# Edge layer of a graph network: another order of work on all engines, and wider VectorE products

## The chip, the cores and the metric

The kernel runs on one core of a Trainium2 chip. A core has five engines that follow their own instruction streams and meet only at semaphores: TensorE (PE in the profile; PEld are its weight loads), VectorE (DVE), ScalarE (ACT), GpSimd (POOL) and SyncE (SP), which here only issues DMAs. The metric is the device time of one execution in microseconds (us). A name with q behind it (POOLq, SPq) is an engine's instruction queue.

## The reference

Two graph layers over 12,500 nodes with 32 features and 212,500 edges, sorted by destination. The first is an attention layer, the second an equivariant edge layer. The change touches the second only; for each edge it computes (cut):

```python
xs, xd = (x[edge_src], x[edge_dst])
s1 = jnp.concatenate([xs[:, :8], xd[:, :8]], axis=1)                       # 16 scalars
v1 = jnp.concatenate([xs[:, 8:].reshape(E, 8, 3), xd[:, 8:].reshape(E, 8, 3)], axis=1)
w = _mlp(emb, fc1_w1, fc1_w2)                                              # 512 weights per edge
vdot1 = jnp.einsum('euk,ek->eu', v1, sh1) / SQRT3
s_t = a1 * (jnp.einsum('eu,euw->ew', s1, Wss) + jnp.einsum('eu,euw->ew', vdot1, Wvv))
v_t = a1 * (jnp.einsum('eu,euw->ew', s1, Wsv)[:, :, None] * sh1[:, None, :] + jnp.einsum('euk,euw->ewk', v1, Wvs))
w2 = _mlp(emb, fc2_w1, fc2_w2)                                             # 384 weights per edge
...                                                                        # the same with s_t, v_t and w2
edge_out = jnp.concatenate([jnp.tanh(scal), (vecs * jnp.tanh(gates)[:, :, None]).reshape(E, 24)], axis=1)
return jax.ops.segment_sum(edge_out * norm[:, None], edge_dst, num_segments=num_nodes)
```

`sh1` is the edge's direction. Every edge has weights of its own, so the sums over u are products element by element, followed by a sum.

## The kernel before

**Tiling.** The function `edge_layer` handles edges in tiles of 128 (one edge per partition), T = 8 tiles to a batch, 208 batches. Each engine runs a `body` once per batch; four bodies stand in one turn of a loop (RING = 4). In body i the engines work on several batches at once. In names, net 0 is the first layer and net 1 the second. The first layer of sums is called a, the second b. A batch is cut into two halves h of HT = 4 tiles and four pairs of tiles.

**The path of one batch.** POOL gathers the source nodes with eight indirect DMAs (L975) and PE makes the destination nodes with 24 small matmuls (L1134, `destinations`). ACT splits both into scalars `s1` and vectors `v1` (L1153, L1154, `split`). POOL multiplies `v1` by the direction (L1024, `along`), and DVE sums that to `vdot` (L1277). PE computes the edge weights of a tile into the PSUM tensors `p_w`, two tiles to a pair (L1044): 512 columns a tile for a, 384 for b. DVE multiplies them pair by pair.

- `multiply_a` writes `prod` with four instructions per pair: `s1` by 256 columns a tile (L1298), `vdot` by 128 (L1302), and for each tile apart `v1` by 128 columns, three times each (L1305).
- POOL issues for each half a DMA that adds the upper eight u of `prod` onto the lower eight (L983, `halve_a`).
- PE sums the remaining eight u by matmuls with the identity into `p_suma` (L1066, `sum_a`), ACT copies it to `suma` (L1176).
- DVE makes the inputs of b from `suma` in five short steps (`mid_steps`, L1319 to L1337), the first two after pair n = 1 of `multiply_a`, the third after n = 2, the last two after n = 3.
- `multiply_b` writes `prodb` with four instructions per pair (L1353, L1357, and L1360 twice); DVE joins two parts of it per half (L1283, `join_b`).
- PE sums over u into `p_sumb` (L1081, `sum_b`), ACT reads it into `th` and `cv` (L1203, L1204), POOL multiplies `th` by the edge weight into `z` (L1015, `weigh`), DVE finishes `z` in three steps (`message_steps`, L1371, L1376, L1383).
- PE scatters `z` by one-hot matmuls into windows (L1099, `windows`), ACT adds them to the node sums (L1228, L1230).

**What sets the order.** It is written out by hand: each engine's `body` is a fixed list, and an engine that waits holds up all behind it. PE may compute the weights of a pair once DVE has read the pair before it in the same half of `p_w` (`w_used`). DVE may write half h of `prodb` once PE has summed what it held (`sumb_mm`), and half h of `prod` after `suma_mm`. PE's body was: weights 2, 3 of a, `sum_a(1)` of the batch before, weights 4, 5, `sum_b(1)` in two parts round weights 6, 7, weights 0, 1 of b, destinations, weights 2, 3, windows of half 0, weights 4, 5, `sum_a(0)`, weights 6, 7, windows of half 1, and `sum_b(0)` in two parts round weights 0, 1 of the next batch.

## Time and profile before

| | us |
|---|---|
| median of 3 runs (6377.78 to 6379.17) | 6378.81 |
| the profiled execution | 6383.62 |
| its span on the core | 6381.8 |

The edge layer takes from about 2,400 us to 6,300 us of the span. In all rows, times are in us unless marked ns. A row of the timeline has the start, the busy time, the engine, the line, the operation, output and inputs, and how many instructions are merged (x2); in square brackets stands how long the engine had been idle before, and who ended that. The starts of two rows give the pitch from one instruction to the next, which is shorter than the busy time where instructions overlap. TensorE's granted clock is given as a share of its full 2.4 GHz.

### The profile page before, as it was taken

The page shows a single profiled execution, that of the slowest core. Times are in us where ns is not written, and L with a number is a line of the kernel's source. Part 1 is how long each engine was busy: PE and PEld are TensorE (multiplying, and loading weights), DVE is VectorE, ACT ScalarE, POOL GpSimd, SP SyncE. Part 2 cuts the span into 40 slices and gives each one's busy share as a digit, 9 for nine tenths or more (in the row PEclk, how much of TensorE's full clock was granted, in tenths as well). Part 3 has the DMA queues.
Part 4 walks back from the last instruction along what each step waited for, and adds up shares of the span by engine and source line. Part 5 has one row for each costly group of instructions (what it writes and reads, how often), then busy time and mean ns, then how long its engine had stood idle before and what let it go on. Part 6 is the DMA issues. An engine that isn't in the chain of part 4 may idle for free. (4 is left out here: it accounts for less than half of the span.)

```text
span 6381.8 us, 134058 instructions
## 1 busy us (share of the span) xinstructions
PE 4374.8 (69%) x29794; PEld 3474.2 (54%) x29794; DVE 4933.3 (77%) x13214; ACT 2474.8 (39%) x7406; POOL 3983.7 (62%) x4166
## 2 busy tenths in 40 slices
PE   3244433433334326888888888888888888888887
PEld 2122222222222225777777777777777777777776
DVE  3355665556555567999999999999999999999995
ACT  1000000000000003555555555556555555555553
POOL 4777777777777505666666666666666666666661
PEclk9866666666666667999999999999999999999997
DMA  4222222222222227777777777777777777777772
GB/s 103 45 61 58 58 61 61 60 58 59 61 61 57 45 44 166 155 150 156 151 152 154 151 155 153 149 155 152 154 153 151 154 152 153 154 151 156 153 151 59
DMA packets 629211, 739.18 MB, mean 116 GB/s; under 512 B 383641, under 2 KB 526745, under 8 KB 626809
## 3 DMA queue, kind: packets, MB, share of 16 engines
q0 software_dynamic: 166400, 384.48, 34.4%
q1 hardware_dynamic: 462376, 350.91, 19.6%
q14 instruction: 406, 3.32, 0.2%
q8 instruction: 29, 0.48, 0.0%
HBM read 313.61 MB, written 94.20 MB: 64 GB/s over the span
## 5 line engine op out<-in xcount | busy, mean ns | idle before, releaser
L975 POOL DMA_INDIRECT source<-table,idx_b x1664 | 1687.5, 1014 | 692.6 <-issue 476.3
L458 POOL DMA_INDIRECT rows<-table,idx_c x1664 | 1617.9, 972 | 573.3 <-issue 506.9
L1066 PE MATMUL p_suma<-prod,ident 128*128 128x192 f32 x6656 | 1300.5, 354 | 21.3 <-DMA prod<-prod 20.8
L1081 PE MATMUL p_sumb<-prodb,ident 128*128 128x192 f32 x6656 | 1241.1, 329 | 99.2 <-DVE prodb L1283 99.1
L1066 PEld LDWEIGHTS p_suma<-prod,ident 128*128 128x128 f32 x6656 | 1212.6, 209 | 85.1 <-DMA prod<-prod 55.6
L1081 PEld LDWEIGHTS p_sumb<-prodb,ident 128*128 128x128 f32 x6656 | 1111.5, 190 | 241.1 <-DVE prodb L1283 96.3
L1044 PE MATMUL p_w<-w_part,hid 96*128 96x512 bf16 (+1 forms) x3328 | 973.5, 358 | 340.7 <-DVE prodb L1360 219.2
L528 PE MATMUL win<-hot,rows 128*35 128x128 f32 x3328 | 652.3, 376 | 753.1 <-DVE hot L764 731.6
L528 PEld LDWEIGHTS win<-hot,rows 128*35 128x35 f32 x3328 | 501.8, 159 | 974.7 <-issue 616.5
L1305 DVE TENSOR_TENSOR prod<-p_w,v 128x384 f32<-128x384 f32 x1664 | 841.3, 547 | 0.0
L776 DVE TENSOR_TENSOR acc<-acc,win 35x128 f32 x1664 | 465.5, 280 | 468.2 <-issue 255.4
L1044 PEld LDWEIGHTS p_w<-w_part,hid 96*128 96x128 bf16 x3328 | 325.8, 98 | 588.3 <-DVE prodb L1360 310.1
L1015 POOL TENSOR_TENSOR z<-th,weight_s 128x128 f32<-128x128 f32 x208 | 84.2, 405 | 794.6 <-ACT cv L1204 790.8
L1298 DVE TENSOR_TENSOR prod<-p_w,s 128x512 f32<-128x512 f32 x832 | 567.1, 682 | 6.7 <-PE p_w L1044 6.7
L983 POOL DMA_DIRECT2D prod<-prod x416 | 409.8, 985 | 259.1 <-DVE prod L1305 171.8
L764 DVE TENSOR_SCALAR hot<-p_a,local,ex_e 128x128 f32<-128x128 f32 x1664 | 538.8, 396 | 0.0
L1185 ACT ACTIVATE absd<-iota_n,local 128x128 f32<-128x128 f32 x1664 | 508.8, 388 | 5.1
L1360 DVE TENSOR_TENSOR prodb<-p_w,vt 128x192 f32<-128x192 f32 x1664 | 506.5, 344 | 0.0
L1228 ACT ACTIVATE acc<-p_win,acc 32x1 f32 x1664 | 421.8, 254 | 132.5 <-ACT v L1154 75.2
L1353 DVE TENSOR_TENSOR prodb<-p_w,in_b 128x384 f32<-128x384 f32 x832 | 453.1, 545 | 25.2 <-PE p_w L1044 24.6
L1176 ACT ACTIVATE suma<-p_suma 128x384 f32<-128x384 f32 x208 | 102.2, 491 | 867.1 <-PE p_suma L1066 867.1
L1230 ACT ACTIVATE acc<-p_win 32x127 f32 x1664 | 419.0, 252 | 0.0
(173 smaller groups left out, 4677.5 us busy)
## 6 DMA issues: line engine op xcount, KB each, us to landing
prod<-prod POOLq DMA_DIRECT2D x416, 768.0 KB, 6.2
dst_row<-local_d SPq DMA_DIRECT2D x208, 512.0 KB, 6.0
hid<-hid_d SPq DMA_DIRECT2D x208, 384.0 KB
hid_d<-high SPq DMA_DIRECT2D x312, 128.0 KB
nodes<-parts_d SPq DMA_DIRECT2D x1664, 24.0 KB
rows<-table,idx_c POOLq DMA_INDIRECT x1664, 2.5
hid_d<-middle SPq DMA_DIRECT2D x208, 128.0 KB
source<-table,idx_b POOLq DMA_INDIRECT x1664
```

The lines of the kernel that those rows point to most:

```text
L458: pool.indirect_dma_start(rows[:, s, t], None, table, bass.IndirectOffsetOnAxis(ap=idx_c[:, s, t:t + 1], axis=0)).then_inc(rows_landed[s][ ...
L528: mm = pe.matmul(win[h][0:R0, j * P:(j + 1) * P], rows[:, s, b * T + t], hot[:, b % 2, t], start=True, stop=True)
L764: dve.tensor_scalar(hot[:, b % 2, t], p_iota, local[:, bass.ds(i * T + t, 1)], ex_e[:, b * T + t:b * T + t + 1], ALU.is_equal, ALU.mult).t ...
L776: dve.tensor_tensor(acc[:, bass.ds(bases[t], P)], acc[:, bass.ds(bases[t], P)], win[t // 4][0:R0, t % 4 * P:(t % 4 + 1) * P], ALU.add).the ...
L975: pool.indirect_dma_start(source[:, b, t], None, table1, bass.IndirectOffsetOnAxis(ap=idx_b[:, b, t:t + 1], axis=0)).then_inc(source_lande ...
L1044: pe.matmul(p_w[t // 2 % 2][:, t % 2, 0:cols.stop - cols.start], hid[:, (b - net) % RING, t // HT, net, t % HT * P:(t % HT + 1) * P], w_pa ...
L1066: mm = pe.matmul(p_suma[:, h * HT * OA:(h + 1) * HT * OA], ident[:], prod[:, h, u], start=(u == 0), stop=(u == 7))
L1081: mm = pe.matmul(p_sumb[:, h * HT * OB:(h + 1) * HT * OB], ident[:], prodb[:, h, :, u, 0:OB], start=(u == 0), stop=(u == 7))
L1185: act.activation(absd[:, t], iota_n[:], ACT.Abs, bias=local[:, bass.ds((i - 2) * T + t, 1)]).then_inc(abs_done, 1)
L1298: dve.tensor_tensor(o[:, :, :, 0:16], pw[:, :, 0:256].rearrange("p t (u o) -> p t u o", u=16), s1[:, r, t:t + 2].unsqueeze(3).to_broadcast ...
L1305: dve.tensor_tensor(o[:, j, :, 24:48].rearrange("p u (k o) -> p u k o", k=3), pw[:, j, 384:512].rearrange("p (u o) -> p u o", u=16).unsque ...
L1360: dve.tensor_tensor(q[:, j, :, 24:48].rearrange("p u (k o) -> p u k o", k=3), pw[:, j, 320:384].rearrange("p (u o) -> p u o", u=8).unsquee ...
```

## The change

- **Products.** The columns of the weights are laid out anew, so that the two tiles of a pair have the parts for `v1` side by side in PSUM. `multiply_a` needs two instructions per pair, one for `v1` (L1303 in the new file) and one for `s1` and `vdot` together (L1309); `vdot` now lies in `s1`, whose rows are `s1, s1, vdot`. `multiply_b` needs three. The number of elements is the same. `w_used` rises once per pair, by two. `v1`, `vr` and `vt` have their three components innermost.
- **DVE's order.** The first two message steps move from after pair 0 of `multiply_b` to after pair 2, and the last one to after pair 3.
- **PE's order.** `sum_b` of both halves now sums the batch i - 2, `sum_b(0)` round weights 6, 7 of a and `sum_b(1)` round weights 4, 5 of b; both groups of windows follow, then `sum_a(0)` in two parts round weights 0, 1 of the next batch.
- **POOL's order.** The second `halve_a` no longer stands behind `weigh`. Gathers stand 2, halve, 2, halve, 1, `along`, `weigh`, 3.
- **ACT's order.** `split` of the next batch stands ahead of the reads of `p_sumb`. The windows of the two halves have columns of their own in `p_win`.
- **Start.** The weights prepared once are 1,600 columns wide, not 896.

VectorE, the second half of a body of the kernel before: the message (L1371, L1376) stands between the first and the second pair of `multiply_b`.

```order
L1353 TENSOR_TENSOR prodb<-p_w,in_b 128x16x24
L1357 TENSOR_TENSOR prodb<-p_w,in_b 128x16x16
L1360 TENSOR_TENSOR prodb<-p_w,vt 128x8x24 x2
L1371 TENSOR_TENSOR msg<-cv,vec_s 128x192
L1376 TENSOR_TENSOR msg<-msg,cv 128x192
L1353 TENSOR_TENSOR prodb<-p_w,in_b 128x16x24
L1357 TENSOR_TENSOR prodb<-p_w,in_b 128x16x16
L1360 TENSOR_TENSOR prodb<-p_w,vt 128x8x24 x2
```

The same place now, from the third pair on; the message (L1374, L1379) stands behind the join of the first half.

```order
L1357 TENSOR_TENSOR prodb<-p_w,in_b 128x16x24
L1361 TENSOR_TENSOR prodb<-p_w,in_b 128x16x16
L1363 TENSOR_TENSOR prodb<-p_w,vt 128x16x24
L1288 TENSOR_TENSOR prodb<-prodb 128x32x16
L1374 TENSOR_TENSOR msg<-cv,vec_s 128x192
L1379 TENSOR_TENSOR msg<-msg,cv 128x192
L1357 TENSOR_TENSOR prodb<-p_w,in_b 128x16x24
L1361 TENSOR_TENSOR prodb<-p_w,in_b 128x16x16
L1363 TENSOR_TENSOR prodb<-p_w,vt 128x16x24
L1386 TENSOR_TENSOR z<-msg,z 128x8x3x8
```

TensorE, from weights 2, 3 of b (L1044) on, in the kernel before: windows, weights 4, 5, and then half 0 of a.

```order
L1042 REGISTER_ALU
L1044 MATMUL p_w<-w_part,hid 128x384 [waits w_used] x2
L1096 REGISTER_ALU [waits hot_done,z_done,weighted]
L1099 MATMUL p_win<-hot,z 32x128 [waits win_added5]
L1099 MATMUL p_win<-hot,z 32x128 x3
L1042 REGISTER_ALU
L1044 MATMUL p_w<-w_part,hid 128x384 [waits w_used]
L1042 REGISTER_ALU
L1044 MATMUL p_w<-w_part,hid 128x384 [waits w_used]
L1061 REGISTER_ALU
L1066 MATMUL p_suma<-prod,ident 128x192 [waits suma_copied,halved_a0]
```

The same place now: half 1 of b (L1085) stands on both sides of weights 4, 5 (L1048), and the windows behind it.

```order
L1045 REGISTER_ALU
L1048 MATMUL p_w<-w_part,hid 128x384 [waits w_used] x2
L1080 REGISTER_ALU
L1085 MATMUL p_sumb<-prodb,ident 128x192 [waits joined_b]
L1085 MATMUL p_sumb<-prodb,ident 128x192 x3
L1045 REGISTER_ALU
L1048 MATMUL p_w<-w_part,hid 128x384 [waits w_used]
L1045 REGISTER_ALU
L1048 MATMUL p_w<-w_part,hid 128x384 [waits w_used]
L1085 MATMUL p_sumb<-prodb,ident 128x192 x4
L1100 REGISTER_ALU [waits hot_done,z_done,weighted]
L1103 MATMUL p_win<-hot,z 32x128 [waits win_added5]
```

GpSimd, one body before: the product `z` with its wait stands ahead of the second halving DMA (L983).

```order
L975 DMA source<-table,idx_b 128x32 [waits ends_read,idx_landed5_1]
L975 DMA source<-table,idx_b 128x32 x2
L983 DMA prod<-prod 128x1536 [waits w_used]
L975 DMA source<-table,idx_b 128x32 x2
L1015 TENSOR_TENSOR z<-th,weight_s 128x8x16 [waits sumb_read]
L983 DMA prod<-prod 128x1536 [waits w_used]
L1024 TENSOR_TENSOR vr<-v,vec_s 128x384 [waits ends_split,vdot_done]
L975 DMA source<-table,idx_b 128x32 x3
```

The same body now: the second halving (L984) waits for VectorE alone, and `z` (L1018) is behind `along`.

```order
L976 DMA source<-table,idx_b 128x32 [waits ends_read,idx_landed5_1]
L976 DMA source<-table,idx_b 128x32
L984 DMA prod<-prod 128x1536 [waits w_used]
L976 DMA source<-table,idx_b 128x32 x2
L984 DMA prod<-prod 128x1536 [waits w_used]
L976 DMA source<-table,idx_b 128x32
L1027 TENSOR_TENSOR vr<-v,vec_s 128x384 [waits ends_split,vdot_done]
L1018 TENSOR_TENSOR z<-th,weight_s 128x8x16 [waits sumb_read]
L976 DMA source<-table,idx_b 128x32 x3
```

The diff, cut to its core:

```diff
-        s1 = sb("s1", [P, 2, T, 16])
-        v1 = sb("v1", [P, 2, T, 3, 16])
-        vr = sb("vr", [P, T, 3, 16])
-        vdot = sb("vdot", [P, 2, T, 16])
+        s1 = sb("s1", [P, 2, T, 16, 3])
+        v1 = sb("v1", [P, 2, T, 16, 3])
+        vr = sb("vr", [P, T, 16, 3])
-        vt = sb("vt", [P, T, 3, 8])
+        vt = sb("vt", [P, T, 8, 3])
...
-        p_w = [st.enter_context(nc.psum_tensor(f"p_w{n}", [P, 2, 512], F32)) for n in range(2)]
-        p_suma, p_sumb = ps("p_suma"), ps("p_sumb")
+        p_ws = ps("p_w", (P, 5 * 512))
+        p_suma, p_sumb = p_ws[:, 4 * 512:5 * 512], ps("p_sumb")
...
                     pe.wait_ge(w_used, n - 3)
-                cols = slice(512, 896) if net else slice(0, 512)
-                pe.matmul(p_w[t // 2 % 2][:, t % 2, 0:cols.stop - cols.start], hid[:, (b - net) % RING, t // HT, net, t % HT * P:(t % HT + 1) * P],
-                          w_part[:, cols], start=True, stop=True).then_inc(w_mm, 1)
+                first, wide, to = ((0, 512, 0), (384, 512, 512), (WB, 384, 128), (WB + 320, 384, 512))[2 * net + t % 2]
+                to += t // 2 % 2 * 1024
+                pe.matmul(p_ws[:, to:to + wide], hid[:, (b - net) % RING, t // HT, net, t % HT * P:(t % HT + 1) * P],
+                          w_part[:, first:first + wide], start=True, stop=True).then_inc(w_mm, 1)
...
-                        pe.wait_ge(joined_b, 2 * i - 1 - h)
-                        if past(lo, 2) and h == 0:
-
-                            pe.wait_ge(sumb_read, 2 * (i - 1))
+                        pe.wait_ge(joined_b, 2 * (i - 2) + 1 + h)
...
                 for j, end in enumerate((source[:, b], dst_v)):
-                    act.activation(s1[:, b % 2, :, 8 * j:8 * j + 8], end[:, :, 0:8], ACT.Copy).then_inc(ends_split, 1)
-                    act.activation(v1[:, b % 2, :, :, 8 * j:8 * j + 8],
-                                   end[:, :, 8:F].rearrange("p t (u k) -> p t k u", k=3), ACT.Copy
+                    act.activation(s1[:, b % 2, :, 8 * j:8 * j + 8, 0:2], end[:, :, 0:8].unsqueeze(3).to_broadcast([P, T, 8, 2]),
+                                   ACT.Copy).then_inc(ends_split, 1)
+                    act.activation(v1[:, b % 2, :, 8 * j:8 * j + 8].rearrange("p t u k -> p t (u k)"), end[:, :, 8:F], ACT.Copy
                                    ).then_inc(ends_split, 1)
...
                 dve.wait_ge(w_mm, a_tiles(i, lo) + t + 2)
-                dve.tensor_tensor(o[:, :, :, 0:16], pw[:, :, 0:256].rearrange("p t (u o) -> p t u o", u=16),
-                                  s1[:, r, t:t + 2].unsqueeze(3).to_broadcast([P, 2, 16, 16]), ALU.mult)
+                dve.tensor_tensor(o[:, :, :, 24:48],
+                                  pw[:, 384:640].rearrange("p (u o) -> p u o", o=8).unsqueeze(2).to_broadcast([P, 32, 3, 8]),
+                                  v1[:, r, t:t + 2].rearrange("p t u k -> p (t u k)").unsqueeze(2).to_broadcast([P, 96, 8]),
+                                  ALU.mult)
                 if t == 0:
                     dve.wait_ge(vdot_done, i + 1)
-                dve.tensor_tensor(o[:, :, :, 16:24], pw[:, :, 256:384].rearrange("p t (u o) -> p t u o", u=16),
-                                  vdot[:, r, t:t + 2].unsqueeze(3).to_broadcast([P, 2, 16, 8]), ALU.mult)
-                for j in range(2):
-                    dve.tensor_tensor(o[:, j, :, 24:48].rearrange("p u (k o) -> p u k o", k=3),
-                                      pw[:, j, 384:512].rearrange("p (u o) -> p u o", u=16).unsqueeze(2).to_broadcast([P, 16, 3, 8]),
-                                      v1[:, r, t + j].rearrange("p k u -> p u k").unsqueeze(3).to_broadcast([P, 16, 3, 8]),
-                                      ALU.mult).then_inc(w_used, 1)
+                dve.tensor_tensor(o[:, :, :, 0:24],
+                                  pw[:, 0:1280].rearrange("p (t o) -> p t o", t=2)[:, :, 0:384],
+                                  s1[:, r, t:t + 2].rearrange("p t u c -> p (t u c)").unsqueeze(2).to_broadcast([P, 96, 8]),
+                                  ALU.mult).then_inc(w_used, 2)
...
-                    dve.tensor_tensor(vt[:].rearrange("p t k o -> p t (k o)"), vt_r[:].rearrange("p t k o -> p t (k o)"),
-                                      sa[:, :, 24:48], ALU.add).then_inc(mid_step, 1)
+                    dve.tensor_tensor(vt[:].rearrange("p t o k -> p t k o"), vt_r[:],
+                                      sa[:, :, 24:48].rearrange("p t (k o) -> p t k o", k=3), ALU.add).then_inc(mid_step, 1)
 
                 def four():
                     dve.wait_ge(mid_step, 5 * i + 3)
-                    dve.tensor_tensor(vt_r[:], vt[:], direction(i).unsqueeze(3).to_broadcast([P, T, 3, 8]), ALU.mult
+                    dve.tensor_tensor(vt_along[:], vt[:], direction(i).unsqueeze(2).to_broadcast([P, T, 8, 3]), ALU.mult
...
+                dve.tensor_tensor(q[:, :, :, OB:QB], pw[:, 0:1024].rearrange("p (c o) -> p c o", o=128)[:, 1:7:5].rearrange("p t (u o) -> p t u o", u=8),
                                   in_b[:, t:t + 2, 8:16].unsqueeze(3).to_broadcast([P, 2, 8, 16]), ALU.mult)
-                for j in range(2):
-                    dve.tensor_tensor(q[:, j, :, 24:48].rearrange("p u (k o) -> p u k o", k=3),
-                                      pw[:, j, 320:384].rearrange("p (u o) -> p u o", u=8).unsqueeze(2).to_broadcast([P, 8, 3, 8]),
-                                      vt[:, t + j].rearrange("p k u -> p u k").unsqueeze(3).to_broadcast([P, 8, 3, 8]),
-                                      ALU.mult).then_inc(w_used, 1)
+                dve.tensor_tensor(q[:, :, :, 24:48].rearrange("p t u (k o) -> p (t u) k o", k=3),
+                                  pw[:, 448:576].rearrange("p (u o) -> p u o", o=8).unsqueeze(2).to_broadcast([P, 16, 3, 8]),
+                                  vt[:, t:t + 2].rearrange("p t u k -> p (t u) k").unsqueeze(3).to_broadcast([P, 16, 3, 8]),
+                                  ALU.mult).then_inc(w_used, 2)
...
-                return [[one, two], [], [three]]
+                return [[], [], [one, two], [three]]
...
```

## Rows read from the trace of the kernel before

**Rows 1.** The page's groups of instructions: gathers, eight per batch, and halving DMAs, two.
```profile
L975 POOL DMA_INDIRECT source<-table,idx_b x1664 | 1687.5, 1014 | 692.6 <-issue 476.3
...
L983 POOL DMA_DIRECT2D prod<-prod x416 | 409.8, 985 | 259.1 <-DVE prod L1305 171.8
```
**Rows 2.** Busy time, instructions, granted clock, DMA share and GB/s in three stretches.
```profile
4000.00:5000.00 1000.00, 887.85 (x6480) 736.22 (x6479) 917.64 (x2323) 589.29 (x1836) 614.98 (x649) 0.96 0.72 153
4532.00:4534.00 2.00, 1.03 (x10) 0.35 (x10) 1.97 (x6) 0.00 (x0) 0.00 (x0) 1.00 0.82 150
4536.00:4538.00 2.00, 2.00 (x8) 2.00 (x7) 2.00 (x7) 1.86 (x9) 1.48 (x2) 0.50 0.00 0
```
**Rows 3.** Waits, 4000 to 5000 us: total, times, longest.
```profile
POOL z L1015 <- ACT cv L1204: 197.2, 53, 4.6
...
DVE in_b L1319 <- ACT suma L1176: 48.4, 54, 1.7
...
DVE msg L1371 <- ACT cv L1204: 23.7, 52, 0.7
```
**Rows 4.** Groups by line and shape, 4000 to 5000 us: busy, mean ns, idle before.
```profile
L1305 DVE TENSOR_TENSOR prod<-p_w,v 128x384 f32<-128x384 f32 x432 | 218.4, 546 | 0.0
L1298 DVE TENSOR_TENSOR prod<-p_w,s 128x512 f32<-128x512 f32 x216 | 147.2, 682 | 0.0
...
L1360 DVE TENSOR_TENSOR prodb<-p_w,vt 128x192 f32<-128x192 f32 x432 | 131.4, 344 | 0.0
...
L1353 DVE TENSOR_TENSOR prodb<-p_w,in_b 128x384 f32<-128x384 f32 x217 | 118.2, 545 | 6.4 <-PE p_w L1044 6.2
...
L1302 DVE TENSOR_TENSOR prod<-p_w,vdot 128x256 f32<-128x256 f32 x216 | 89.2, 413 | 0.0
...
L1383 DVE TENSOR_TENSOR z<-msg,z 128x192 f32<-128x192 f32 x54 | 22.4, 414 | 0.0
...
L1332 DVE TENSOR_TENSOR vt_r<-vt,vec_s 128x192 f32<-128x192 f32 x54 | 18.8, 349 | 0.0
```
**Rows 5.** Timeline of VectorE over one pair of the first layer.
```profile
4523.47 0.68 DVE L1298 TENSOR_TENSOR prod<-p_w,s 128x512 f32<-128x512 f32 x1
4524.07 0.41 DVE L1302 TENSOR_TENSOR prod<-p_w,vdot 128x256 f32<-128x256 f32 x1
4524.40 1.01 DVE L1305 TENSOR_TENSOR prod<-p_w,v 128x384 f32<-128x384 f32 x2
```
**Rows 6.** Timeline of all engines: TensorE after VectorE frees a pair.
```profile
4508.83 1.46 PE L1081 MATMUL p_sumb<-prodb,ident 128*128 128x192 f32 x8
...
4515.49 0.61 DVE L1360 TENSOR_TENSOR prodb<-p_w,vt 128x192 f32<-128x192 f32 x2
...
4516.16 0.10 PEld L1044 LDWEIGHTS p_w<-w_part,hid 96*128 96x128 bf16 x1 [0.17 <-DVE prodb L1360]
...
4516.36 2.84 PE L1066 MATMUL p_suma<-prod,ident 128*128 128x192 f32 x16
...
4530.63 0.49 PE L1044 MATMUL p_w<-w_part,hid 96*128 96x384 bf16 x2
```
**Rows 7.** Timeline of all engines: the two halving DMAs and the sum behind one.
```profile
4508.78 0.99 POOL L983 DMA_DIRECT2D prod<-prod  x1 [0.98 <-DVE prod L1305]
...
4517.49 0.98 POOL L983 DMA_DIRECT2D prod<-prod  x1
...
4524.37 2.65 PEld L1066 LDWEIGHTS p_suma<-prod,ident 128*128 128x128 f32 x16 [0.15 <-DMA prod<-prod]
```
**Rows 8.** The halving line L983, 4000 to 5000 us: from issue to landing.
```profile
DMA to landing us min/median/max: 6.0/6.2/6.5
```
**Rows 9.** Timeline of all engines: two places of ScalarE.
```profile
4516.04 0.28 ACT L1203 ACTIVATE th<-p_sumb 128x128 f32<-128x128 f32 x1 [2.94 <-issue]
...
4527.44 0.49 ACT L1176 ACTIVATE suma<-p_suma 128x384 f32<-128x384 f32 x1 [3.90 <-PE p_suma L1066]
```
**Rows 10.** Timeline of VectorE at the start of the edge layer.
```profile
2429.45 0.58 DVE L1277 TENSOR_REDUCE vdot<-vr 128x128 f32<-128x384 f32 x1 [9.86 <-POOL vr L1024]
```

More of the change, by code:

```diff
@@ L991, in body @@
                 if has(lo, -2):
-                    gather(kn, bn, i + 2, ahead, range(0, 3))
+                    gather(kn, bn, i + 2, ahead, range(0, 2))
                 if has(lo, 0):
@@ L995, in body @@
                 if has(lo, -2):
-                    gather(kn, bn, i + 2, ahead, range(3, 5))
+                    gather(kn, bn, i + 2, ahead, range(2, 4))
+                if has(lo, 0):
+                    halve_a(i, lo, 1)
+                if has(lo, -2):
+                    gather(kn, bn, i + 2, ahead, range(4, 5))
+                if has(lo, -1):
+                    along((b + 1) % RING, i + 1, None if lo is None else lo + 1)
                 if has(lo, 2):
                     weigh(b, i - 2, lo)
-                if has(lo, 0):
-                    halve_a(i, lo, 1)
-                if has(lo, -1):
-                    along((b + 1) % RING, i + 1, None if lo is None else lo + 1)
                 if has(lo, -2):
@@ L1106, in body @@
                 weights(4, 5, net=0)
-                sum_b(1, range(0, 4))
+                sum_b(0, range(0, 4))
                 weights(6, 7, net=0)
-                sum_b(1, range(4, 8))
+                sum_b(0, range(4, 8))
                 weights(0, 1, net=1)
@@ L1113, in body @@
                 weights(2, 3, net=1)
+                sum_b(1, range(0, 4))
+                weights(4, 5, net=1)
+                sum_b(1, range(4, 8))
                 windows(0)
-                weights(4, 5, net=1)
-                sum_a(0, range(0, 8))
+                windows(1)
                 weights(6, 7, net=1)
-                windows(1)
-                sum_b(0, range(0, 4))
+                sum_a(0, range(0, 4))
                 if has(lo, -1):
@@ L1396, in body @@
                         step()
-                for n, steps in enumerate(message + [[]]):
+                for n, steps in enumerate(message):
                     if has(lo, 1):
```

70 lines of the change are left out of this document (37 added, 33 removed).

## Prediction

> **What bounds the kernel now.** I read the page first for the number of batches: two halving DMAs a batch, 416 of them, so 208 batches [rows 1]. Then the busy time of a steady stretch [rows 2]: 1000 us hold 54 batches (432 instructions of L1305 at eight a batch [rows 4]), so a body takes 18.52 us, and the bodies together 208 x 18.52 = 3852 us of the span. VectorE is busy 917.6 / 54 = 16.99 us of each, TensorE 16.4 (modelled), GpSimd 11.4, ScalarE 10.9; the DMA engines are at 0.72. VectorE's time sets the pace. Third, its waits [rows 3]: 48.4 / 54 = 0.90 us a body for `suma`, 0.44 for `cv`; with smaller ones, 18.52 - 16.99 = 1.53 us. What lies behind the first of them is on GpSimd: `z` waits 197 us for `cv` [rows 3], and the second halving DMA stands behind it in the queue. It was issued at 4517.49, 8.7 us after the first [rows 7], and PE's sum of that half started only at 4524.37, when it had landed. The sum, the copy `suma` [rows 9] and VectorE's first step on it follow one another.
>
> **The products.** Durations of 256, 384 and 512 elements are 413, 546 and 682 ns [rows 4]: 1.05 ns an element and about 144 ns fixed. Of that, part is overlapped: 512 elements have a pitch of 4524.07 - 4523.47 = 0.60 us and 256 one of 0.33 [rows 5], which is 1.05 ns an element and 0.06 us an instruction. The elements stay, so only the 0.06 goes. Layer a loses 4 x 2 instructions a body, layer b 4 x 1: 12 x 0.06 = 0.72 us. Products of 768 elements are not in the trace; by the line they take 0.95 us each, pitch 0.87. A pair of a falls from 1.86 to 1.74 us, one of b from 1.33 to 1.26.
>
> **Layouts.** One small step now writes three words apart (`vt`). The nearest rows: `z`, written so, takes 414 ns, and the same 192 elements written in a run 349 [rows 4]. So +0.07 us; from below it costs nothing. Reads of runs in the reductions could give back some hundredths; I count none. The Trainium skill speaks against this step: Vector Engine (DVE) Microarchitecture Reference, section 5.2 Measured stream behaviour on trn2, gives 2.5 ns a column for outputs that step on at every element, against 1.05 for runs. By that the step would cost 0.28 us more, 58 us over all bodies. The row of `z` shows a third of a nanosecond more per element, and the row decides.
>
> **The waits that go.** I walk through one new body with 0 at the end of the last product of pair 0 of b, with pitches of the rows before.
> - VectorE: pair 1 until 1.2, pair 2 from 2.0 (below) to 3.2, join 3.8, message 4.6, pair 3 until 5.9, `z` and `vdot` 6.6, join 7.2, pairs 0 and 1 of a until 10.7, first steps on `suma` until 11.1, pair 2 12.9, step 13.2, pair 3 15.0, two steps 15.6, pair 0 of b 16.9.
> - First halving: VectorE's half is done at 10.8. I allow 0.6 to the issue (an estimate; the engine in [rows 7] had waited 0.98), and 4524.37 - 4517.49 = 6.9 from the row's start until PE goes on; the page of the DMA itself says 6.0 to 6.5 [rows 8]. It lands at 18.3, that is 1.4 of the next body; PE asks for it at 3.0. Slack 1.6.
> - Second halving: done at 15.0, issued at 15.6, landed at 22.5, that is 5.6. PE wants it behind weights 2, 3 of a, which need pair 3 of b (5.9), so at 6.5. Slack 0.9. The sum of 16 matmuls takes 2.8 [rows 6], then the copy of 0.49 [rows 9]: `suma` is there at 10.0, and VectorE wants it at 10.7. The wait of 0.90 goes, and a halving could be 1.6 us late in all before VectorE felt it.
> - `cv` comes from `sum_b(1)`, over at 1.9; ScalarE has it at about 2.6, VectorE wants it at 3.8. The 0.44 goes.
> - GpSimd: between halvings stand two gathers of 1.01 us and a gap of about 0.3 each [rows 1]; behind the second, one gather, `along` and `z`, until about 3.6, then five gathers until 10.3, ahead of the next halving at 11.4. ScalarE: `suma` at 9.5, eight `absd` and `hot` until 13.4, then 2.94 us of address loads [rows 9], so `split` ends at about 0.6, before the reads of `p_sumb` at 2.0. Both fit by about 1 us. Moving `split` ahead costs nothing under that cover; without it its 1.2 us would delay `cv`, which has 1.2 us to spare.
>
> **The wait that comes.** Pair 2 of b may overwrite its half of `prodb` only when PE has done `sum_b(1)`, and the second part of that now stands behind weights 4, 5, which wait until VectorE has read pair 0. From rows 6: VectorE ends at 16.10, PE's weights of the one tile left begin with a load at 16.16, the next sum at 16.36. Now both tiles wait, so another 0.16 us (the pair's matmuls take 0.49, less overlap): the sum starts 0.42 after 0 and takes 1.46 [rows 6], 1.9 in all, 2.0 with the semaphore. VectorE is through pair 1 at 1.2. So it idles 0.74 us (0.8 of pitch). Less than 0.5 would need the weights free of the wait; more than 2.0 would need the half clock for the whole sum. I take 0.74. PE itself is not late there: weights 2, 3 of b start when pair 3 of a is read (15.0), the first part of the sum ends at 16.8, as pair 0 of b does.
>
> **Start.** The casts and scalings of the weights grow with 1600 / 896 columns, some microseconds, beside VectorE's wait of 9.86 us for `vr` [rows 10]: nothing. Uncovered it would be under 5 us, once.
>
> **Sum.** 16.99 - 0.72 + 0.07 - 0.08 (two stops become one, and a stopped instruction shows its tail) = 16.26 busy, + 0.74 = 17.0 us a body. Bodies before vary, with TensorE's clock for one thing: it is 0.96 in the mean and 0.50, the 1.2 GHz level, at 4536 to 4538, after PE had stood idle for half of 4532 to 4534 [rows 2]. PE will have fewer such gaps, but its sum is now on the path; I add 0.1. So 17.1, a gain of 1.42 x 208 = 295 us: the profiled 6383.6 becomes 6089, and, 4.8 us lower as the median of the runs stands to it, **6084 us**. With 16.9 a body it is 6042, with 17.4 it is 6146.
>
> **Rivals.**
> 1. The wait for `suma` half survives. Two halving DMAs now start 4.2 us apart, not 8.7, so the second queues behind the first, with 512 KB rows and nodes beside. For it: DMA share 0.72 of the whole, which becomes 0.78. Against: landing stayed within 6.0 to 6.5 whatever ran beside it [rows 8]. Beyond a delay of 1.6 us it costs one for one; 2.1 late gives 17.6 a body, 6188 us; range 6150 to 6290.
> 2. The new wait is larger, since PE comes late or runs its sum at half clock. 1.46 us more in every third body is 0.5: also 6188. For it: the halved clock of rows 2. Against: that followed a gap that the new order fills in part.
> 3. The order does not do what it says: the first wait stays whole, 0.90, beside the new one: 17.9 + 0.1, 6271 us. Against: the slack of 1.6 above.
> 4. Slower than before: the new shapes of products stream more slowly, all of a and the `v` part of b, 4 x 1536 + 4 x 384 = 7680 elements a body. It decides from 1.42 / 7680 = 0.18 ns more per element, 1.23 for 1.05. At the 0.34 ns that rows 4 show for a stepped output it is 2.6 us a body, 19.7, and the time 6625. Against: the `v` products of before read in the same broadcast way at 1.05.
>
> **How the numbers follow.** Forecast 0.62, rival 1 0.16, rival 2 0.12, rival 3 0.05, rival 4 0.05. Faster by over 0.2% (about what a measurement of this kernel can tell from no change): all but rival 4 and a sliver, 0.94; same 0.01; slower 0.05. The range goes from 6040 to 6215: it leaves out rivals 3 and 4, a third of rival 1 and little of the forecast's lower end.
>
> **What would show it.** Right: L1303 and L1309 at about 0.95 us each, the pair 1.74 apart; no wait for `suma` or `cv`; a wait of about 0.7 us a body at the product of pair 2 of b, released by `sum_b`; second halving issued 4 to 5 us after the first. Wrong: products over 1.0 us (rival 4), VectorE still waiting for `suma` with PE waiting for the DMA (rival 1), or a wait over 1 us at pair 2 with a clock under 0.96 (rival 2).

## The result, and the profile after

| | before | after | forecast |
|---|---|---|---|
| median of the timed runs, us | 6378.99 (4 runs, 6377.78 to 6380.20) | 6072.66 (4 runs, 6071.21 to 6078.62) | 6084, range 6040 to 6215 |
| ratio | 1 | 0.9522 (0.9505 to 0.9538) | |
| span of the profiled execution | 6381.8 | 6071.7 | |
| mean body in the steady stretch | 18.52 | 17.11 | 17.1 |

The time fell by 306 us, near the forecast. The page of the changed kernel gives the busy times of the engines and the groups of the new products; L1303 and L1309 are the two products of a pair of the first layer, L1357 is the first product of a pair of the second.

```profile
PE 4187.5 (69%) x29794; PEld 3356.8 (55%) x29794; DVE 4718.6 (78%) x10718; ACT 2493.5 (41%) x7406; POOL 4018.0 (66%) x4166
...
L1303 DVE TENSOR_TENSOR prod<-p_w,v 128x768 f32<-128x768 f32 x832 | 790.7, 950 | 7.2 <-PE p_w L1070 7.2
L1309 DVE TENSOR_TENSOR prod<-p_w,s 128x768 f32<-128x768 f32 x832 | 791.4, 951 | 0.0
L1357 DVE TENSOR_TENSOR prodb<-p_w,in_b 128x384 f32<-128x384 f32 x832 | 458.7, 551 | 161.4 <-PE p_sumb L1085 160.6
```

768 elements take 0.95 us, as the line through [rows 4] had it. The same steady stretch as in [rows 2]: PE, PEld, DVE, ACT and POOL busy, granted clock, DMA share, GB/s.

```profile
4000.00:5000.00 1000.00, 905.67 (x7010) 761.07 (x7009) 931.19 (x1810) 643.46 (x1986) 677.08 (x700) 1.00 0.75 165
```

The granted clock is now 1.00 of 2.4 GHz, where it was 0.96. The waits of that stretch (total, times, longest) answer to [rows 3]:

```profile
POOL prod L984 <- DVE prod L1309: 120.2, 94, 2.1
...
DVE prodb L1357 <- PE p_sumb L1085: 44.4, 58, 2.1
ACT suma L1181 <- issue: 44.0, 15, 3.1
...
DVE in_b L1323 <- ACT suma L1181: 20.3, 15, 1.5
POOL z L1018 <- ACT cv L1215: 17.4, 24, 0.7
```

VectorE's wait for `cv` is gone. GpSimd's 197 us for `cv` are 17, and it now waits for VectorE. The wait for `suma` is left 15 times in 58 bodies. The new one, at pair 2 of the second layer behind `sum_b(1)`, comes in every body. In the timeline, 4504 to 4522 us, two of these stand one undisturbed body apart, 16.72 us:

```profile
4505.24 0.56 DVE L1357 TENSOR_TENSOR prodb<-p_w,in_b 128x384 f32<-128x384 f32 x1 [0.72 <-PE p_sumb L1085]
...
4514.49 0.99 POOL L984 DMA_DIRECT2D prod<-prod  x1 [1.43 <-DVE prod L1309]
...
4518.63 0.99 POOL L984 DMA_DIRECT2D prod<-prod  x1 [0.52 <-DVE prod L1309]
...
4521.96 0.56 DVE L1357 TENSOR_TENSOR prodb<-p_w,in_b 128x384 f32<-128x384 f32 x1 [0.72 <-PE p_sumb L1085]
```

The halvings are 4.1 us apart, not 8.7 as in [rows 7], and land in 6.0 to 6.2 us. A body is measured here from VectorE's first step on `suma` (L1323) to the next one. Three of four are 16.72 us long and every fourth is longer, 18.06 to 18.31 us in this stretch, about 1.4 more; with one more long one (17.83), the mean is 17.11. In the fourth body ScalarE starts `suma` late, with nothing that it waited for:

```profile
4476.63 0.25 ACT L1235 ACTIVATE acc<-p_win 32x127 f32 x1
4479.74 0.49 ACT L1181 ACTIVATE suma<-p_w 128x384 f32<-128x384 f32 x1 [2.86 <-issue]
...
4480.39 0.23 DVE L1323 TENSOR_TENSOR in_b<-suma 128x64 f32<-128x64 f32 x1 [1.28 <-ACT suma L1181]
```

A turn of the loop is four bodies.

### The profile page after: what moved, and what is told of

Same layout as the page of the kernel before. It is cut to its first block and busy times, and to the rows that moved or that the text cites. A ratio compares the mean times of both kernels' runs of the same rounds, so it can differ in the third digit from the quotient of the medians.

```text
span 6071.7 us, 131170 instructions
## 1 busy us (share of the span) xinstructions
PE 4187.5 (69%) x29794; PEld 3356.8 (55%) x29794; DVE 4718.6 (78%) x10718; ACT 2493.5 (41%) x7406; POOL 4018.0 (66%) x4166
## 5 line engine op out<-in xcount | busy, mean ns | idle before, releaser
L976 POOL DMA_INDIRECT source<-table,idx_b x1664 | 1720.2, 1034 | 719.0 <-issue 500.6
L1085 PE MATMUL p_sumb<-prodb,ident 128*128 128x192 f32 x6656 | 1229.6, 328 | 1.0 <-DVE prodb L1288 1.0
L1070 PE MATMUL p_w<-prod,ident 128*128 128x192 f32 x6656 | 1189.1, 326 | 7.6 <-DMA prod<-prod 7.6
L1048 PE MATMUL p_w<-w_part,hid 96*128 96x512 bf16 (+1 forms) x3328 | 921.4, 359 | 344.6 <-DVE prod L1309 316.6
L1085 PEld LDWEIGHTS p_sumb<-prodb,ident 128*128 128x128 f32 x6656 | 1119.7, 191 | 62.4 <-issue 6.4
L1070 PEld LDWEIGHTS p_w<-prod,ident 128*128 128x128 f32 x6656 | 1114.1, 190 | 71.4 <-DMA prod<-prod 10.2
L1303 DVE TENSOR_TENSOR prod<-p_w,v 128x768 f32<-128x768 f32 x832 | 790.7, 950 | 7.2 <-PE p_w L1070 7.2
L1309 DVE TENSOR_TENSOR prod<-p_w,s 128x768 f32<-128x768 f32 x832 | 791.4, 951 | 0.0
L984 POOL DMA_DIRECT2D prod<-prod x416 | 410.8, 987 | 509.4 <-DVE prod L1309 442.7
L1048 PEld LDWEIGHTS p_w<-w_part,hid 96*128 96x128 bf16 x3328 | 271.7, 97 | 658.5 <-DVE prod L1309 430.4
L1357 DVE TENSOR_TENSOR prodb<-p_w,in_b 128x384 f32<-128x384 f32 x832 | 458.7, 551 | 161.4 <-PE p_sumb L1085 160.6
L1363 DVE TENSOR_TENSOR prodb<-p_w,vt 128x384 f32<-128x384 f32 x832 | 456.9, 549 | 0.0
L1361 DVE TENSOR_TENSOR prodb<-p_w,in_b 128x256 f32<-128x256 f32 x832 | 345.6, 415 | 0.0
L572 ACT ACTIVATE hid<-p_hid 128x512 f32<-128x512 f32 x104 | 61.9, 595 | 634.4 <-PE p_hid L492 634.4
```

The lines of the kernel that those rows point to most:

```text
L976: pool.indirect_dma_start(source[:, b, t], None, table1, bass.IndirectOffsetOnAxis(ap=idx_b[:, b, t:t + 1], axis=0)).then_inc(source_lande ...
L1048: pe.matmul(p_ws[:, to:to + wide], hid[:, (b - net) % RING, t // HT, net, t % HT * P:(t % HT + 1) * P], w_part[:, first:first + wide], sta ...
L1070: mm = pe.matmul(p_suma[:, h * HT * OA:(h + 1) * HT * OA], ident[:], prod[:, h, u], start=(u == 0), stop=(u == 7))
L1085: mm = pe.matmul(p_sumb[:, h * HT * OB:(h + 1) * HT * OB], ident[:], prodb[:, h, :, u, 0:OB], start=(u == 0), stop=(u == 7))
L1303: dve.tensor_tensor(o[:, :, :, 24:48], pw[:, 384:640].rearrange("p (u o) -> p u o", o=8).unsqueeze(2).to_broadcast([P, 32, 3, 8]), v1[:, r ...
L1309: dve.tensor_tensor(o[:, :, :, 0:24], pw[:, 0:1280].rearrange("p (t o) -> p t o", t=2)[:, :, 0:384], s1[:, r, t:t + 2].rearrange("p t u c ...
```

## The experiments

The prediction rests on two claims that the result alone does not prove: that VectorE's time set the pace of the kernel before, so that each part has a price that can be added; and that the late second halving caused the wait for `suma`. The first runs take the parts one at a time. The letters R, V and A to D name theories that are stated in the expectations. Times are medians; each ratio is to runs of the kernel before beside it, with its 95% interval.

### x_products: the new products and layouts, in the old order

The edit is the diff's part in `multiply_a`, `multiply_b`, `split`, `mid_steps` and the weights' layout; every `body` stays as before.

> The new products and layouts in the old order of all engines. Theory R (ring): the kernel before is paced by a closed ring without VectorE: ScalarE copies suma, builds the one-hots, loads addresses, reads cv; GpSimd makes z and only then issues the second halving DMA; it lands 6.9 us later, TensorE sums it, and ScalarE copies suma again. In the rows of before that is 4546.28 to 4564.26 to 4582.29, 18.0 us undisturbed. Then shorter products only lengthen VectorE's waits: 6340 to 6380 us, and the waits of VectorE for suma and cv grow by about 0.7 us a body together. Theory V (VectorE sets the pace, as the prediction's sum takes it): 0.72 to 0.8 us a body comes off, 208 times: 6210 to 6230 us.

**6382.7 us, ratio 1.0002 (0.9992 to 1.0012).** The 0.72 us a body brought nothing. Waits, 4000 to 5000 us:

```profile
POOL z L1016 <- ACT cv L1206: 228.9, 54, 4.7
...
DVE in_b L1320 <- ACT suma L1178: 73.5, 54, 2.2
DVE msg L1371 <- ACT cv L1206: 47.9, 54, 1.1
```

Against [rows 3] the wait for `suma` grew by 25.1 us and that for `cv` by 24.2, while VectorE's busy time fell from 917.6 to 873.2, by 44.4. What VectorE saved it waited. It did not set the pace: something else did, which holds next to none of its savings.

### x_order: the new order, with the products cut as before

```diff
+                for j in range(2):
+                    dve.tensor_tensor(o[:, j, :, 24:48].rearrange("p u (k o) -> p u k o", k=3), ...
...
+                dve.tensor_tensor(o[:, :, :, 0:16], sv[:, :, :, 0:16], ...
+                dve.tensor_tensor(o[:, :, :, 16:24], sv[:, :, :, 16:24], ...
```

> The new order with products cut as before: four per pair in both layers, 12 more VectorE instructions a body than the changed kernel. In the new order VectorE sets the pace by both theories, so 12 x 0.065 = 0.8 us a body comes back, less some of the stall that ScalarE causes once in four bodies: 6215 to 6240 us. If TensorE or the DMAs set the pace of the changed kernel, it stays below 6120 us.

**6268.4 us, 0.9824 (0.9808 to 0.9841).** That is 28 us over the expected range. So the order alone brings 112 us, the products alone nothing, both together 306. Behind this order the products are worth 196 us, 0.94 a body, more than the 0.72 of 12 x 0.06. An undisturbed body gives just that: 17.44 us here, 16.72 in the changed kernel. The rest comes from TensorE's clock. The wait at pair 2 is 57.8 us in 56 times here, and two kinds stand behind the mean: 40 are of 0.66 us, and 16 of 1.79 to 1.99. In one of the long ones, shown below, `sum_b(1)` ran partly at the lower clock (its second part, the row of TensorE, took 2.00 us for 1.47, with a granted clock of 0.63 in the mean of 4434.6 to 4437.0):

```profile
4418.60 0.56 DVE L1359 TENSOR_TENSOR prodb<-p_w,in_b 128x384 f32<-128x384 f32 x1 [0.66 <-PE p_sumb L1085]
...
4435.28 2.00 PE L1085 MATMUL p_sumb<-prodb,ident 128*128 128x192 f32 x8
...
4437.41 0.56 DVE L1359 TENSOR_TENSOR prodb<-p_w,in_b 128x384 f32<-128x384 f32 x1 [1.99 <-PE p_sumb L1085]
```

In the changed kernel 56 of the 58 waits are of 0.72 us and two are longer (1.83, 2.12).

### x_halve: before, with only the second halving moved

```diff
+                if has(lo, 0):
+                    halve_a(i, lo, 1)
                 if has(lo, 2):
                     weigh(b, i - 2, lo)
-                if has(lo, 0):
-                    halve_a(i, lo, 1)
```

A ring is a closed chain of steps, each of which waits for the one before it, that comes back to its first step one body later; its length is then a lower bound of the body. Theory R saw in the trace of before a ring without VectorE: `suma`, ScalarE's address loads, `cv`, GpSimd's `z`, the second halving, `sum_a(1)`, `suma`. The timeline of before shows one round of it, 4546.28 to 4564.26, 17.98 us:

```profile
4546.28 0.49 ACT L1176 ACTIVATE suma<-p_suma 128x384 f32<-128x384 f32 x1 [4.41 <-PE p_suma L1066]
...
4553.22 0.38 ACT L1204 ACTIVATE cv<-p_sumb 128x256 f32<-128x256 f32 x1
...
4553.86 0.40 POOL L1015 TENSOR_TENSOR z<-th,weight_s 128x128 f32<-128x128 f32 x1 [3.52 <-ACT cv L1204]
4554.38 0.98 POOL L983 DMA_DIRECT2D prod<-prod  x1
...
4561.35 2.79 PE L1066 MATMUL p_suma<-prod,ident 128*128 128x192 f32 x16
4564.26 0.49 ACT L1176 ACTIVATE suma<-p_suma 128x384 f32<-128x384 f32 x1 [3.71 <-PE p_suma L1066]
```

> The kernel before with one exchange in GpSimd's list: the second halving DMA ahead of weigh (the product z). Theory R: this alone opens the ring; VectorE's wait of 0.90 us a body for suma goes, the one for cv stays; a body falls from 18.5 to 17.5 or 17.6 us: 6170 to 6200 us. If the ring is not what binds (theory V, where only waits are shortened by moving the message and the sums too), it changes by less than 60 us: over 6320 us.

**6369.5 us, 0.998 (0.9971 to 0.999).** A clear miss: the ring was opened and 12 us came of it. The timeline of x_halve shows what holds the body at 18.12 us instead (4461.26 to 4479.38), with the halving issued at 4466.31 and long landed:

```profile
4461.26 0.22 DVE L1319 TENSOR_TENSOR in_b<-suma 128x64 f32<-128x64 f32 x1 [1.00 <-ACT suma L1176]
...
4466.31 0.98 POOL L983 DMA_DIRECT2D prod<-prod  x1 [1.87 <-DVE prod L1305]
...
4467.80 0.38 ACT L1204 ACTIVATE cv<-p_sumb 128x256 f32<-128x256 f32 x1
...
4468.21 0.36 DVE L1371 TENSOR_TENSOR msg<-cv,vec_s 128x192 f32<-128x192 f32 x1 [0.47 <-ACT cv L1204]
...
4472.41 1.57 PE L1081 MATMUL p_sumb<-prodb,ident 128*128 128x192 f32 x8 [0.82 <-DVE prodb L1283]
...
4475.98 2.76 PE L1066 MATMUL p_suma<-prod,ident 128*128 128x192 f32 x16
...
4479.38 0.23 DVE L1319 TENSOR_TENSOR in_b<-suma 128x64 f32<-128x64 f32 x1 [0.61 <-ACT suma L1176]
```

A second ring, of the same length. It shares with the first the way from `sum_a(1)` over `suma` and ScalarE to `cv`, and parts from it there. VectorE stops at its message step for `cv`; pair 1 and the join stand behind it; TensorE waits for the join to start `sum_b(0)`, and `sum_a(1)` stands behind that in its list.

### x_msg and x_msg_only: the message products moved

```diff
-                return [[one, two], [], [three]]
+                return [[], [], [one, two], [three]]
```

x_msg has this on top of x_halve, x_msg_only on top of the kernel before.

> The kernel before with the second halving ahead of the multiplication by th and cv (as in x_halve, 18.5 us a body), and the two message products of VectorE moved from behind pair 0 to behind pair 2 of the second layer. Theory A (TensorE's list sets the pace: from VectorE's read of pair 0 of b it runs without a gap through sum_a(0), two windows, sum_b(0) and sum_a(1), and only then can ScalarE copy suma): the wait for cv goes, 0.45 us a body, but the wait for suma grows by the same, and the time stays within 20 us of x_halve, 6350 to 6385. Theory B (the wait for cv is a step of its own on the ring): 0.45 x 208 = 94 us less than x_halve, about 6275.

**6202.8 us, 0.972 (0.9704 to 0.9737).** Neither theory had it: 167 us less than x_halve, where B said 94. Not only the wait for `cv` leaves the ring but the two products too, 0.7 us of VectorE's time ahead of pair 1; that split of the gain is argued from the list, not measured. Most bodies are 17.2 us, where an undisturbed one of x_halve is 18.2.

> The kernel before with the message products behind pair 2 alone; the second halving stays behind the multiplication by th and cv. Theory C (before has two closed rings of nearly the same length: one through VectorE, message, pair 1, its join, sum_b(0), sum_a(1), suma, 18.5 us; one through th, cv, GpSimd, the second halving, sum_a(1), suma, 18.0 us in the trace of before, without VectorE's products): the first goes to 17.2, the second stays, so 18.0 to 18.1 a body, 0.45 x 208 = 94 us less than before, 6270 to 6300. Theory D (the second halving's place has no part in it): 6203 as x_msg.

**6376.4 us, 0.9992 (0.9983 to 1.0002).** The message's move alone is worth 5 us, which is not clear of noise, the halving's alone 12, both together 177. Two rings of about 18.1 us that run side by side in the kernel before account for that: opening one leaves the other. Theory C had this mechanism, but its 6270 to 6300 was missed by 76 us, because it took 18.0 for the mean body. Rounds of before in which TensorE's clock falls are longer. In the first row below `sum_a(0)` runs at the 0.50 of [rows 2]; the second is the round shown above (length, busy times, and then the granted clock):

```profile
4527.44:4546.28 18.84, 17.34 (x122) 14.69 (x121) 17.13 (x43) 10.88 (x34) 11.49 (x12) 0.91 0.70 150
4546.28:4564.26 17.98, 15.77 (x122) 12.95 (x121) 16.93 (x43) 10.89 (x35) 11.66 (x13) 1.00 0.75 157
```

Of the 53 rounds of before from 4000 to 5000 us (`suma` to `suma`), 31 have the full clock, with a median of 18.15 us, and 22 a lower one, with a mean of 18.87. These 22, and five of the 31 that are longer than the rest (18.5 to 19.4, cause open), make the mean of 18.5. x_msg_only has 24 such rounds of 53.

### x_msg_prod and x_msg_new: the wide products on both

> As x_msg_only, with the wide products and layouts of the changed kernel. Theory C: the ring through GpSimd and the second halving holds no product of VectorE's, so the same as x_msg_only within 20 us. Theory D: 0.3 to 0.7 us a body less than x_msg, 6060 to 6140.

**6383.3 us, 1.0005 (0.9995 to 1.0014)**, 7 us above x_msg_only: as theory C had it, the ring through GpSimd holds no product.

> As x_msg (message products moved, second halving early), with the wide products and layouts. Theory C: on the ring from in_b through two pairs of a, the first two pairs of b and their join lie two pairs of a at 0.13 us less each and two of b at 0.07 us less each, 0.4 us of the ring; 0.4 x 208 = 83 us less than x_msg, 6100 to 6140. If instead VectorE's whole busy time set the pace in x_msg: 0.72 x 208 = 150 us less, 6040 to 6065.

**6182.8 us, 0.9691 (0.9674 to 0.9707)**, only 20 us below x_msg: a miss. The wait for `suma` doubled (60.2 us in 56 times for 29.9), and TensorE met a new wait in its windows, for ScalarE's additions:

```profile
DVE in_b L1320 <- ACT suma L1178: 60.2, 56, 1.7
...
PE p_win L1101 <- ACT acc L1232: 13.1, 43, 0.4
```

From pair 0 of b to the copy of `suma` TensorE's list is dense here: weights, `sum_a(0)`, windows, `sum_b(0)`, weights, `sum_a(1)`, 10.5 us. The undisturbed round did not get shorter at all: among the bodies at full clock the median is 17.25 us in x_msg and 17.38 here. The new wait, 0.3 us in 43 bodies, is a part of the reason; the rest stays open.

### x_sumb and x_sumb_new: sum_b(0) behind sum_a(1)

On top of x_msg and of x_msg_new. `sum_b(0)` leaves that list, sums the batch i - 2 like `sum_b(1)`, and takes its place round weights 6, 7; `sum_b(1)` moves behind weights 0, 1 of b (the waits are adapted, cut here):

```diff
                 weights(4, 5, net=0)
-                sum_b(1, range(0, 4))
+                sum_b(0, range(0, 4))
                 weights(6, 7, net=0)
-                sum_b(1, range(4, 8))
+                sum_b(0, range(4, 8))
                 weights(0, 1, net=1)
+                sum_b(1, range(0, 8))
...
                 windows(1)
-                sum_b(0, range(0, 4))
...
-                sum_b(0, range(4, 8))
```

> As x_msg, and sum_b(0) moved on TensorE from behind windows(1), ahead of sum_a(1), to behind it, with sum_b(1) behind that. The products are those of the kernel before. Theory A (TensorE's list between pair 0 of b and the copy of suma sets the pace): 2.9 us leave that list, more than the wait for suma of about 1 us, so VectorE becomes the bound with its 17.0 us a body: 1.5 us less x 208 = 310 us less than x_halve, 6055 to 6130, and hardly a wait for suma. Theory B (something else holds VectorE back at 18.5 us a body): within 40 us of x_halve, 6330 to 6400.

**6030.4 us, 0.9452 (0.9437 to 0.9468).** With the products of before this is faster than the changed kernel. The stretch is VectorE's at last:

```profile
4000.00:5000.00 1000.00, 944.87 (x7115) 741.82 (x7114) 991.72 (x2554) 652.87 (x2016) 669.08 (x712) 1.00 0.78 168
```

It is busy 99% of the time and the clock is at 1.00. The time is 25 us under theory A's range: the mean body is 16.84 us and VectorE's busy time in it 16.7, not 17.0.

> As x_sumb, with the wide products and layouts of the changed kernel. By theory A VectorE's own time sets the pace: 873/54 = 16.2 us a body as in x_products, less what the message steps lose where they no longer run beside GpSimd: 16.0 to 16.5 us a body, so 0.7 x 208 = 145 us less than x_sumb, 5910 to 5990. By theory B about 6370 as x_halve and x_products.

**5939.1 us, 0.9312 (0.9296 to 0.9327)**, as theory A had it. Here, where VectorE sets the pace, the wide products are worth 91 us. It is not the full 145, because TensorE now holds VectorE at pairs of b for 17.7 us in 1000, where it was 3.7: 0.23 us a body, 48 us in all.

### x_pe: the changed kernel with sum_b(1) round weights 2, 3

```diff
-                weights(2, 3, net=1)
                 sum_b(1, range(0, 4))
-                weights(4, 5, net=1)
+                weights(2, 3, net=1)
                 sum_b(1, range(4, 8))
+                weights(4, 5, net=1)
```

> The changed kernel with TensorE's list altered at one place: the two parts of sum_b(1) stand on both sides of weights 2, 3 of layer b, no longer round weights 4, 5. VectorE's wait of 0.72 us a body at the third pair of b is then for nothing but weights 4, 5, which are ready about 1.1 us after pair 0 is read, when VectorE needs them. Theory: the wait goes and 0.72 x 208 = 150 us with it, 5920 to 5950 us. Rival: TensorE, with 15.5 us of work in a body of 17, has the idle time before weights 2, 3 for a reason, its parts come late elsewhere (weights 2, 3 or sum_a), and the wait only moves: 6040 to 6080 us.

**5904.9 us, 0.9256 (0.924 to 0.9271)**, 168 us under the changed kernel and the fastest here. The wait at pair 2 is gone, and `in_b <- suma` is left 14 times (12.5 us).

```profile
4000.00:5000.00 1000.00, 948.87 (x7368) 795.80 (x7368) 983.19 (x1909) 676.76 (x2099) 719.96 (x739) 1.00 0.81 174
```

So the new wait was real and on the path: 0.77 x 208 = 160 us, and a little more came, 15 us past the range. An undisturbed body fell from 16.72 to 15.90 us.

### x_ring: the changed kernel with z ahead of the second halving again

```diff
+                if has(lo, 2):
+                    weigh(b, i - 2, lo)
                 if has(lo, 0):
                     halve_a(i, lo, 1)
...
-                if has(lo, 2):
-                    weigh(b, i - 2, lo)
```

> The changed kernel with one exchange undone: weigh again stands ahead of the second halving DMA. Theory R: the ring closes again, and split (1.2 us) now stands in it ahead of the read of cv: 18.0 + 1.2 = 19.2 us a body or more, 6500 to 6650 us, slower than the kernel before. By the prediction's slack of the second halving (1.6 us in all, against an issue 4.8 us later) it is 3.2 us a body more, 6740. If the exchange matters little beside the other moves: within 60 us of 6073.

**7174 us, 1.1242 (1.1219 to 1.1264).** More than any theory said. The timeline:

```profile
4509.73 0.49 ACT L1181 ACTIVATE suma<-p_w 128x384 f32<-128x384 f32 x1 [8.02 <-PE p_w L1070]
...
4518.48 0.38 ACT L1215 ACTIVATE cv<-p_sumb 128x256 f32<-128x256 f32 x1
...
4519.17 0.40 POOL L1018 TENSOR_TENSOR z<-th,weight_s 128x128 f32<-128x128 f32 x1 [8.51 <-PE p_win L1103]
4519.68 0.99 POOL L984 DMA_DIRECT2D prod<-prod  x1
...
4532.56 0.49 ACT L1181 ACTIVATE suma<-p_w 128x384 f32<-128x384 f32 x1 [7.70 <-PE p_w L1070]
```

In the new order `cv` comes 8.8 us after `suma` (6.9 before), because `sum_b(1)` stands later; the round through it is 22.8 us. That is 1.9 of the 4.9 us over a round of before. Another 2.7 are the clock: TensorE stands still for 4.01 us until the late halving lands, and then runs `sum_a(1)` at 0.50, 5.49 us for 2.8.

```profile
4526.95 5.49 PE L1070 MATMUL p_w<-prod,ident 128*128 128x192 f32 x16 [4.01 <-DMA prod<-prod]
```

So with the new place of `sum_b` the late halving costs 1,100 us, where the same exchange on the kernel before was worth 12.

### x_turn: the changed kernel with eight bodies to a turn of the loop

```diff
-            with eng.Fori(1, NB // RING - 1) as k:
-                for b in range(RING):
-                    body(k, b, None)
+            with eng.Fori(0, (NB // RING - 2) // 2) as j:
+                for q in range(2):
+                    for b in range(RING):
+                        body(2 * j + (1 + q), b, None)
```

> The changed kernel with eight bodies to a turn of the loop, not four; nothing else differs. In its trace VectorE waits 1.3 us for suma once in four bodies, since ScalarE starts the copy about 2 us late there. Theory T: the delay belongs to the loop's turn; half as many turns, half as many delays: 25 x 1.3 = 33 us less, about 6040 us, with the wait once in eight bodies. Rival: the delay has another period (addresses or DMAs of four buffers): 6073 us, the wait still once in four.

**6087.1 us, 0.9542 (0.9526 to 0.9558).** No gain, where theory T had 33 us. The long body now comes once in eight, but it takes 18.7 to 22.7 us, where it was 18.0 to 18.4 at every turn; 20.16 at the turn near 4000 us. The mean body is 17.12 us, for 17.11. TensorE and VectorE stand still there without a releaser:

```profile
4001.04 1.03 PE L1049 MATMUL p_w<-w_part,hid 96*128 96x512 bf16 x2 [2.64 <-issue]
...
4001.58 0.96 DVE L1304 TENSOR_TENSOR prod<-p_w,v 128x768 f32<-128x768 f32 x1 [1.88 <-issue]
```

The page's DMA queues show instructions being fetched (packets, MB, share), first of the changed kernel and then of x_turn:

```profile
q14 instruction: 405, 3.31, 0.2%
q8 instruction: 29, 0.48, 0.0%
```

```profile
q8 instruction: 274, 4.49, 0.3%
q14 instruction: 623, 5.10, 0.3%
```

3.8 MB became 9.6. The stall belongs to the turn, and the longer turn pays more for each. The Trainium skill, Runtime: NRT & Kernel Launch, section Instruction fetch mechanics, says that a taken branch to a page not at hand forces a fetch of it before execution goes on. More bytes are fetched where the stall is longer, which fits; that a fetch is what ScalarE waits for in the changed kernel, or TensorE and VectorE in x_turn, was not tested apart.

## Why the prediction was right, and where it was not

**What bounds the kernel (wrong).** "VectorE's time sets the pace" is the step that failed. 917.6 us busy in 1000 with an idle rest looked like a bound, but x_products shows that 0.72 us a body less of it gives nothing. Two rings of about 18.1 us held the body. The sum was right all the same, because the change opens both rings, and takes `sum_b(0)` out of TensorE's dense list besides; after that VectorE's time plus the new wait is the length of an undisturbed body, which is how the sum was made. The prediction walked through the new body, and the walk held; its account of the old one did not, and that the whole change happened to open both rings was, by that account, luck. Whoever had used it to price the products alone would have said 150 us and got none.

**The waits that go (half right).** The one for `cv` went, and the one for `suma` is left in one body of four, at the loop's turn. But the wait for `suma` was not the late halving's alone: x_halve moved it and kept 44.2 of 48.4 us of wait. The message step, which the prediction used only as a place where `cv` is wanted, was the other half.

**The products (right).** 0.87 of pitch and 0.95 us for 768 elements, as the line said.

**Layouts (right).** `vt` takes 417 ns, and 348 before: +0.07 us. The 0.28 us more that the prediction worked out from the Trainium skill, Vector Engine (DVE) Microarchitecture Reference, section 5.2 Measured stream behaviour on trn2, did not show. Its row is for outputs that step on by 24 words, and the step here is three words: the measured row decides for this step and says nothing on the other. These rows are the steady stretch of after, by shape:

```profile
L1331 DVE TENSOR_TENSOR vt<-vt_r,suma 128x192 f32<-128x192 f32 x59 | 24.6, 417 | 0.0
L1386 DVE TENSOR_TENSOR z<-msg,z 128x192 f32<-128x192 f32 x58 | 24.3, 418 | 0.0
...
L1379 DVE TENSOR_TENSOR msg<-msg,cv 128x192 f32<-128x192 f32 x58 | 20.7, 358 | 2.0
```

**VectorE's sum (mis-sized).** 931.19 us busy in 1000 at a mean body of 17.11 are 15.93 us a body, where the term was 16.26: 0.33 less. 0.10 is the message step L1379, 358 ns where the same step before took 458:

```profile
L1376 DVE TENSOR_TENSOR msg<-msg,cv 128x192 f32<-128x192 f32 x54 | 24.7, 458 | 1.9
```

Before, GpSimd's `z` ran beside it. 0.06 are the two reductions, 536 and 353 ns for 571 and 376: the hundredths that the prediction left out. x_products, in the old order, had 0.82 us a body less than before, where the terms for products and layouts come to 0.65. So a part came with the new layouts and not with the order. The remaining 0.17 I cannot give to single rows. The 0.08 for stops was an estimate, and no run shows it apart.

**The wait that comes (right).** 0.72 us in an undisturbed body for 0.74, in the place named, and x_pe shows its worth by taking it away.

**The allowance for the clock (wrong in kind, too small).** 0.1 us was allowed, and the clock went to 1.00: only 2 of 58 bodies hold a stretch below it, where 22 of 53 rounds of before did. Instead the turn of the loop costs about 1.4 us in every fourth body, 0.35 each, as the wait for `suma` (20.3 us in 1000). The errors nearly cancel, and that is luck too: 15.93 busy, 0.76 at pair 2, 0.35 for `suma` and 0.07 of small gaps are 17.11, where the prediction had 16.26, 0.74 and 0.1. Undisturbed, a round fell from 18.15 to 16.72 us, by 1.43; the disturbed ones add 0.38 to the mean before, mainly by the clock, and 0.39 after, by the loop's turn.

**The rest of the 310.** Between the profiled spans lie 310.1 us. From the first `vdot` sum to the end, where 2429.45 [rows 10] became 2417.76, they are 3952.3 and 3653.9: 298.4 less, for 295 foretold. The other 11.7 us lie ahead, where nothing of the change stands but the preparation of the weights, whose casts and scalings grew by 2.7 us (from 5.5 to 8.2 in x_pe). In the experiments that point came between 2424 and 2433 us, without pattern; x_turn, the same code up to there, has 2428.38, and from there on 3656.0 us, 2 more than the changed kernel. So those 12 us are hardly the change's, and their cause stays open. They are also nearly the whole 11 us by which the median lies under the forecast, and a few of the differences to the changed kernel above hold some: x_pe is 168 us under it in all, but 179 from that point on, and x_order 196 over it in all and 189 from there.

**Rivals.** 1 did not come: the halvings landed in 6.0 to 6.2 us. 2 came in two bodies of 58 only, but it was near: with the products of before in the same order (x_order) `sum_b(1)` came late in 16 of 56 bodies, by about 1.3 us each, where rival 2 named 1.46 in every third; the one looked at above ran at the lower clock. Rival 3, a surviving wait for `suma`, came in one body of four, from another cause. Rival 4 did not: 1.05 ns an element holds at 768.

The medians of the runs by order and products. Each is compared above with runs of the kernel before beside it; between two runs a few us say nothing.

| | products of before | wide products | difference |
|---|---|---|---|
| order of before | 6379 | 6383 | +4, within the interval |
| message moved | 6376 | 6383 | +7 |
| and second halving moved | 6203 | 6183 | -20 |
| and `sum_b(0)` moved | 6030 | 5939 | -91 |
| the change's order | 6268 | 6073 | -196 |

## What to carry to other kernels

Before an edit is priced by a busy engine's time, look for closed rings: follow one buffer from a step to the same step of the next turn and compare the round's length with the period. If two rings have the period's length, each repair alone brings almost nothing (5 and 12 us here) and both together much (177), so a null result of one does not refute it; try the pair. Compare undisturbed rounds first, and count the disturbed ones apart: the mean mixes them. A step in a fixed list costs what stands behind it: a short product that waits can hold an engine three steps on.
